# Sort and gather in a two-layer graph kernel: the place step with its one-hot stationary, and steps 1.33 groups apart

**Trace summary.** How to read it: one execution, slowest core, us unless ns; L and a number is a source line. 1 busy time by engine, 2 the same in 40 slices (tenths; PEclk the granted TensorE clock), 3 DMA queues, 4 the chain that set the end, 5 groups by cost and what they waited for, 6 DMA issues and landing times. The chain is left out here.

```text
span 5879.7 us, 77412 instructions
## 1 busy us (share of the span) xinstructions
PE 2626.6 (45%) x19172; PEld 2074.9 (35%) x19172; DVE 3052.6 (52%) x8516; ACT 2071.5 (35%) x5988; POOL 3246.9 (55%) x3364
## 2 busy tenths in 40 slices
PE   4435434444344354353334444444444445454442
PEld 3224323333233233232232434343433334343432
DVE  8445355455354364363236555555555555555557
ACT  4233433333333333343343333333333333333333
POOL 4464564654654654654645555555555555555554
PEclk9556566566565565565556666666666666666666
DMA  3222322322322322322324333333333333333333
GB/s 96 63 75 58 77 69 58 83 61 62 87 60 61 87 56 61 84 57 64 85 49 124 100 104 100 103 101 101 104 99 105 100 104 101 103 102 101 103 99 69
DMA packets 258610, 496.17 MB, mean 84 GB/s; under 512 B 73651, under 2 KB 168363, under 8 KB 258188
## 3 DMA queue, kind: packets, MB, share of 16 engines
q0 software_dynamic: 153968, 371.50, 24.9%
q1 hardware_dynamic: 96700, 116.10, 7.3%
q10 hardware_dynamic: 7520, 3.61, 0.2%
HBM read 471.43 MB, written 59.32 MB: 90 GB/s over the span
## 5 line engine op out<-in xcount | busy, mean ns | idle before, releaser
L550 POOL DMA_INDIRECT got<-hk_table,dst x1563 | 1564.4, 1001 | 1333.4 <-PE bank L1024 703.3
L1502 POOL DMA_INDIRECT kv<-kv_table,dst_i x1611 | 1524.1, 946 | 1083.5 <-DVE wv_s L1543 627.8
L782 DVE TENSOR_TENSOR acc<-acc,bank 128x129 f32 x2187 | 634.2, 290 | 1234.4 <-remote 581.4
L1022 PE MATMUL bank<-got,oh 128*128 x2187 | 620.0, 289 | 1335.6 <-DVE acc L782 758.6
L1653 PE MATMUL bank<-q,ohT 128*128 x4833 | 585.5, 269 | 1277.3 <-issue 983.4
L1561 DVE TENSOR_TENSOR acc<-acc,bank 128x136 f32 x1611 | 464.0, 288 | 1145.1 <-remote 1119.0
L1653 PEld LDWEIGHTS bank<-q,ohT 128*128 128x128 bf16 x4833 | 404.5, 120 | 1367.3 <-issue 1363.6
L1125 ACT ACTIVATE oh<-away 128x384 bf16<-128x384 bf16 x733 | 383.1, 523 | 1341.0 <-remote 795.0
L1022 PEld LDWEIGHTS bank<-got,oh 128*128 128x128 bf16 x2187 | 284.6, 130 | 1519.4 <-issue 1227.8
L1663 PE MATMUL bank<-wv_s,oh_f 128*128 128x136 f32 x3222 | 757.0, 394 | 98.9 <-issue 94.0
L1663 PEld LDWEIGHTS bank<-wv_s,oh_f 128*128 128x128 f32 x3222 | 650.7, 284 | 231.4 <-issue 225.5
(11 more groups left out here) (216 smaller groups left out, 3271.4 us busy)
## 6 DMA issues: line engine op xcount, KB each, us to landing
lane_r<-lane_of_slot SPq DMA_DIRECT2D x269, 192.0 KB
slots_by_bin<-sorted_chunk SPq DMA_DIRECT2D x637, 61.0 KB
kv<-kv_table,dst_i POOLq DMA_INDIRECT x1611
got<-hk_table,dst POOLq DMA_INDIRECT x1563
kv_table<-qkv SPq DMA_DIRECT2D x12, 512.0 KB, 2.9
hk_table<-hk POOLq DMA_DIRECT2D x6, 772.0 KB, 5.8
own_part<-oh ACTq DMA_DIRECT2D x24, 128.0 KB, 1.8
out<-o SPq DMA_DIRECT2D x12, 256.0 KB
```

The lines of the kernel that those rows point to most:

```text
L550: g.indirect_dma_start(out=got[:, (tile0[k] + t) % RING0, :], out_offset=None, in_=hk_d, in_offset=bass.IndirectOffsetOnAxis(dst0[:, k % 2 ...
L782: v.tensor_tensor(out=o, in0=o, in1=total0(u)[:, i * W0:(i + 1) * W0], op=ALU.add)\
L1022: t.matmul(o, w, low, start=True, stop=False)
L1502: g.indirect_dma_start(out=kv[:, r, i, :], out_offset=None, in_=kv_d, in_offset=bass.IndirectOffsetOnAxis(dst_i[:, t:t + 1], 0))\
```

**Starting point.**

| what | value |
|---|---|
| median of 3 runs | 5887.54 us |
| the profiled execution, its own time and its span | 5881.43 us, 5879.7 us |
| busy: PE, PEld, DVE, ACT, POOL | 45%, 35%, 52%, 35%, 55% |
| gathers of this layer (L550) | 1563, mean 1001 ns, from 139.6 to 3032.6 us |
| POOL idle ahead of them | 1333.4 us, of it 703.3 us until matmuls of L1024 |
| place matmuls (L975) | 3128, mean 278 ns |
| twelve of them in a row (one step) | 1.48 us at 1164.35, 0.83 us at 1180.50 |
| PE idle ahead of L975 until "issue" | 134.4 us |
| slots and destinations of one turn (L673 to L678) | end at 1047.9 and 1272.0 us |

**Computes.**

```python
edge_index = jnp.stack([src, dst])
h = jnp.maximum(_layernorm(x, axis=-1), 0.0)
x = x + _L0_gnn_ref(h, edge_index, L0_gnn_kernel, L0_gnn_bias)
...
# in _L0_gnn_ref
msg = x[col] * ew[:, None]
sums = jax.ops.segment_sum(msg, row, num_segments=n)
...
h = jnp.concatenate([reduced, x], axis=1) @ kernel + bias
```

**Modification.** In `place` the operands trade sides: `oh_t` of a column is stationary, and both halves of `val` stream past it in one matmul of 256 columns, 6 matmuls a step and no longer 12. What lands in `bank[4]` is thereby turned over: `vv` now goes to `vT` directly, and the gather's `dst0` is read from the transpose in `bank[2]`, so it is made by a new function, one stage after `slots`. Step i stands at group 1 + 4i // 3, before at 1 + 3i // 2; with 21 steps the first stage stands at group 29, before at 32.

```diff
--- before.py
+++ after.py
@@ -403,8 +403,8 @@
             return k, tile - tile0[k]
 
 
-        step_at = lambda g, n: [i for i in range(n) if 1 + 3 * i // 2 == g]
-        stage_at = lambda n, j: 1 + 3 * n // 2 + 2 * j
+        step_at = lambda g, n: [i for i in range(n) if 1 + 4 * i // 3 == g]
+        stage_at = lambda n, j: 1 + 4 * n // 3 + 2 * j
         turn_groups = lambda k: max(groups0(k - 1) if k else 0,
                                     stage_at(len(pieces(tiles_of(k), PB)), 4) if k < CHUNKS else 0)
         nodes = lambda u: range(2 * u, min(2 * u + 2, BINS))
@@ -672,8 +672,10 @@
                     after(v, c)
                     v.scalar_tensor_tensor(out=vv[:, :], in0=bank[4][:, P:2 * P], scalar=1024.0, in1=low[:, :],
                                            op0=ALU.mult, op1=ALU.add).then_inc(s_v, 1)
-                    v.wait_ge(s_v, k + 1)
-                    c.inc(v.tensor_copy(v_i[:, :], vv[:, :]))
+
+                def destinations(k):
+                    v.wait_ge(s_vt, k + 1)
+                    c.inc(v.tensor_copy(v_i[:, :], bank[2][:, 256:256 + P]))
                     after(v, c)
                     v.tensor_scalar(out=dst0[:, k % 2, :], in0=v_i[:, :], scalar1=8191, scalar2=None,
                                     op0=ALU.bitwise_and).then_inc(s_dst, 1)
@@ -865,6 +867,7 @@
                         values(i + 1)
                     pair(NEXT + i)
                 slots(0)
+                destinations(0)
                 incidences(0)
                 runs(0)
                 bins_one_hot(1)
@@ -906,6 +909,8 @@
                                 runs(k)
                         if n and g == stage_at(n, 0):
                             slots(k)
+                        if n and g == stage_at(n, 1):
+                            destinations(k)
                         if n and g == stage_at(n, 2):
                             rows_of_slots(k)
                         if n and g == stage_at(n, 3):
@@ -971,11 +976,9 @@
                     if a == 0 and k:
                         t.wait_ge(s_v, k)
                     for j in range(b - a):
-                        for l in range(2):
-                            ins = t.matmul(bank[4][:, l * P:(l + 1) * P],
-                                           val[:, q % 2, l * BLK:(l + 1) * BLK, :, j].rearrange("p w j -> p (w j)"),
-                                           oh_t[:, q % 2, j, :], start=(a == j == l == 0),
-                                           stop=(b == tiles_of(k) and j == b - a - 1 and l == 1))
+                        ins = t.matmul(bank[4][:, 0:2 * P], oh_t[:, q % 2, j, :],
+                                       val[:, q % 2, :, :, j].rearrange("p w j -> p (w j)"),
+                                       start=(a == j == 0), stop=(b == tiles_of(k) and j == b - a - 1))
                     ins.then_inc(s_plc, 1)
 
                 def turn(k):
@@ -1102,11 +1105,11 @@
                     a.activation(low[:, :], bank[4][:, 0:P], ACT.Copy).then_inc(s_low, 1)
 
                 def keep(k):
-                    a.wait_ge(s_vt, k + 1)
+                    a.wait_ge(s_v, k + 1)
                     if k == 0:
                         a.wait_ge(s_zero, 16 * 5)
                     a.activation(vT[:, k, :].rearrange("p (j w) -> p w j", w=BLK),
-                                 bank[2][:, 256:256 + P].rearrange("p (w j) -> p w j", j=JS), ACT.Copy).then_inc(s_vTs, 1)
+                                 vv[:, :].rearrange("p (w j) -> p w j", j=JS), ACT.Copy).then_inc(s_vTs, 1)
 
                 def hot(k, g):
                     u = group0[k] + g
```

**Effect.** Slower: a run takes 1.6% more time than it did.

The kernel became slower: 5987.72 us median (5977.66 to 5995.25, 8 runs) against 5890.23 us (5879.52 to 5907.99, 8 runs), a ratio of 1.016, 95% interval [1.0145, 1.0175]. That is 97 us; the forecast was 28.

The account below looks back on a forecast made before the run. Until group 16 of each turn VectorE and TensorE handing over work set the pace, then the gathers; 6 - 2.5 - 1 = 2.5 us a turn, 30 us over twelve turns, gave 5915 us, range 5862 to 5962.

Parts of the forecast that it names:

- Held stretch longer by 6 us a turn: Ahead of group 16, two more steps (4.7 us) and the incidences (3.2 us), less 2 us absorbed by idle VectorE time.
- 2 to 3 us a turn given back by the gathers' stretch: After group 16, the running stretch loses the moved work: shorter gathers, TensorE sooner at a group, 2 to 3 us back.
- 1 us a turn saved by the swap: In the place matmuls, half the instructions with the same streamed columns: at most 1 us a turn from fewer instruction gaps.
- The gathers' destinations made one stage later, at no cost: Destinations at group 31 against 32, next chunk let in at group 36: free except about 1 us before the first gather.
- 1 us ahead of the very first gather: At the kernel's first gather, the only cost expected from destinations coming one stage later: about 1 us.
- The way to the other side: Fewer issue gaps and earlier-ending steps save 4 us a turn more, ending at 5865 us; faster by over 0.2%: 0.25.

**Why the prediction was right in direction and wrong in size.**

**The main cause.** In each turn of the kernel before there is a stretch of 36 to 51 us (74 in the first turn) in which the ring of gathered tiles is full and GpSimd issues nothing, until group 17 of the turn is through. This held stretch lasts as long as VectorE and TensorE, handing work to each other, take to get there. The closer spacing puts two more steps of the sort ahead of that point, and in half of the turns the incidences too (short operations of VectorE, 3.2 us together), and nothing runs there that could hide them. With the spacing changed alone the kernel took 5974.38 us, 79 us more than the kernel before (ratio 1.014 [1.0123, 1.0157]), of the 97 us of the whole change. With the first ten steps left at their old groups, and only the later ones closer, it took 5896.85 us (ratio 1.0014): the early end of the sort costs 5 us, the work moved into the held stretch costs the rest. Moving only the incidences out again gave 5942.52 us, so about 28 of the 79 us are theirs (the profile shows 20 of them, in five turns) and 51 belong to the two steps and what is left. The other 18 of the 97 us come from the swapped matmuls.

**Held stretch longer by 6 us a turn: right in size, in part by luck.** It was worked out from 7.9 us of added VectorE work a turn, of which 2 were to be absorbed. With the spacing alone the twelve stretches grew from 559.3 to 631.5 us, 6.0 each. But VectorE's busy time in them grew by 3.6 us each and not by 7.9, and nothing was absorbed: VectorE was idle 2.4 us more in each (its waits for TensorE's products of the ranks rose from 7.1 to 52.6 us over eleven stretches, others fell). Two things had been counted in full that were not new in full. In six of the twelve turns the incidences (3.2 us) already lay in the held stretch, beside a wait of TensorE of 5.9 us; with the incidences moved behind the stretch five of the other turns got 4.0 us shorter each, and these six did not. And a part of the added steps falls into the first 20 to 25 us of a turn, in which GpSimd still issues gathers: inside the twelve stretches began 112 of VectorE's `oh_t` products (one a step) before and 128 with the spacing alone, 1.3 more in each and not 2, and as many reductions (81 and 82). How the 2.4 us of waiting come about was not tested by a run of its own. The stretch also ends at group 17 and not at 16, which changes no count of VectorE's steps.

**2 to 3 us a turn given back by the gathers' stretch: this step failed.** The argument was that steps taken out of it make gathers shorter and let TensorE reach a group sooner. The single gathers did become a little shorter, 1001 ns before, 993 with the spacing alone. But the stretch of 122 gathers stayed: 181.6 us before, 182.8 with the spacing alone, 182.5 in the changed kernel, 183.1 with one step in every group. Steps in that stretch cost next to nothing, so taking them out gives nothing back. What sets its length (the gathers' issue, at 1.25 us apiece 152 us, and the waits for ring places between) was not taken apart.

**1 us a turn saved by the swap: this step failed too, and its sign was wrong.** The reason given, "the streamed columns stay the same", counted columns and left out where they lie. Streaming `val` takes every sixth fp16 value, 12 bytes apart. A step's six matmuls took 2.22 us from first to last at the lower clock and 2.20 at the full one, where the twelve of 128 contiguous columns took 1.48 and 0.83 us; alone, with nothing else running, 256 columns took 0.11 us up to 4 bytes apart and 0.34 at 12, at either clock. With the swap alone the kernel took 5934.21 us, 39 us more (ratio 1.0068 [1.0051, 1.0085]), and TensorE was busy 38.9 of the 41.1 us of a held stretch, 31.4 of 39.1 before. Together with the spacing it added about 1.5 us a held stretch (52.6 to 54.1 us). The Trainium skill, in "SBUF — State Buffer", section "Specifications (TRN2)", says that SBUF lines are 16 bytes and that full bandwidth wants at least two hits to a line. At 12 bytes that rule points the right way; at 8 bytes, two hits to a line, 256 columns took 0.23 us at the high clock against 0.11 at 4 bytes, so there the measurement decides against it.

**The sum.** Forecast were 6 - 2.5 - 1 = 2.5 us a turn. Measured over twelve turns were 97 us, 8.1 a turn: 6.6 with the spacing alone, where the forecast had 3.5, and 1.5 more with the swap on top, where it had 1 less. In the profile the held stretches grew by 7.5 us each (559.3 to 649.0 us over twelve), and the stretches of gathers gave nothing back but grew by 0.9. Two of three terms failed, both towards too little.

**The gathers' destinations made one stage later, at no cost: right.** With the swap alone they come at group 34, two ahead of the group at which the ring lets the next chunk in, and the stretches of gathers were still 180.6 us on average. The forecast's 1 us ahead of the very first gather did not show: it set out at 139.6 us before, 139.5 with the swap alone and 136.0 in the changed kernel.

**The way to the other side** (fewer place instructions end TensorE's issue gaps, and an earlier end of the steps frees the rest of the turn) did not come about: half the place matmuls are gone, TensorE's idle time until "issue" ahead of them fell only from 57.2 to 42.7 us, and their busy time rose from 334.4 to 581.2 us. With the sort ending early and the first ten steps in place, the kernel was 5 us slower and not faster.

**Is it really VectorE, when TensorE was busy 43.4 of 47.4 us in the changed kernel?** With `val` stored so that the streamed values lie 8 and 4 bytes apart, TensorE's step fell from 2.22 to 1.50 us while VectorE's grew by 0.33 us; the kernel went to 6034.81 us and the held stretch from 54.1 to 59.1 us. The busier engine was relieved (6.6 us less busy in each held stretch) and the stretch still grew, by 5.0 us, with VectorE 5.8 us busier. So in the changed kernel VectorE's work decides. TensorE's work counts too, where it can't run beside VectorE's: with the swap alone it was busy 10.7 us more in each stretch, which grew by 4.8 us; on top of the closer spacing the swap adds 1.5.

**What to carry to other kernels.**

Before work is moved along a pipeline, find the stretches in which its slowest resource can't run at all: work that goes into one is paid, unless it fits beside a wait that is there anyway (here TensorE's 5.9 us in every other turn), and work that comes out of a stretch where another limit rules gives nothing back. A loop's average busy share shows neither; cut it at the group where the limit changes, and count by step index what stands ahead of that cut. When a matmul's operands trade sides, compare the byte distance of the streamed values as well as the number of columns.

**What the runs showed of the hardware.**

- The price of a streaming matmul went by the distance of its fp16 values: per 256 columns 0.11 us at 2 and 4 bytes, 0.23 at 8 and 0.28 at 10, at the high clock; 0.34 at 12, at the high clock and with the clock at half; 0.45 at 16 and 0.46 at 32, with the clock at half. A matmul of values 12 bytes apart gained nothing from the higher clock: six in a row took 2.20 us at it and 2.22 at the lower one, where twelve of half the width with contiguous values took 0.83 and 1.48.
- TensorE's granted clock fell from 2.4 to 1.2 GHz while it was busy all the time: from 1.00 in the stretch 6003.5 to 6005.9 us to 0.50 in 6008 to 6016 us, inside the matmuls at 12 bytes, and it stayed at half through those at 16 and 32. Before it fell, TensorE had streamed ever slower matmuls, without a gap. In the held stretch shown, the granted clock was 0.63 before, 0.58 with the swap alone and 0.54 in the changed kernel, although TensorE was busy a larger share of it. Busy time in the profile did not keep the clock up here.
- Two VectorE products of 1024 and 512 fp16 values took 1.28 us together, where one of 1536 took 0.95 us.
